# Splitting the accumulated output of a two-layer MoE block kernel into two tensors of 256 columns

## The chip, the cores and the metric

One Trainium2 chip, all 8 cores. Each core runs the same program on one of the 8 batch elements; no core talks to another. The time of a run is the device time of the slowest core in microseconds (us), and the figure given for a kernel is the median of several runs. Profile times count from the first instruction of a core's span.

## The reference

`x` is (8, 512, 512) and `ctx` is (8, 512, 512), in float32. The first half adds a gated cross attention, the second half a gated block of causal attention and a mixture of experts. The cut version, with shapes per batch element:

```
x = x + tanh(g_xattn) * cross_attention(layernorm(x), ctx)      # 16 heads of 32, + b_proj
h = layernorm(x)
r = h + causal_attention(rmsnorm(h, w_ln1))                     # 16 heads, latent keys, rope
y = rmsnorm(r, w_ln2)
probs = softmax(y @ Wgate + expert_bias)                        # 8 experts
top 2 experts of each token, their probabilities normalised to sum 1
expert_e(y) = (silu(y @ Wg[e]) * (y @ Wu[e])) @ Wd[e]           # 512 -> 256 -> 512
x = x + tanh(g_ffn) * (r + shared_expert(y) + sum over the 2 experts of p * expert_e(y))
```

## The kernel before

Every core holds its 512 tokens (`T`) of 512 columns (`C`) in SBUF in four tiles of 128 tokens (`TT`). The program is written out by hand: one instruction stream for each engine, with semaphores between them. SyncE (`sp`) loads weights, ScalarE (`act`) also issues a few stores, GpSimd (`pool`) issues the indirect transfers, and each engine works its own list strictly in order.

The first 280 us are the two attentions and the norms. After that comes the mixture of experts, where the change lies:

- The normalised rows go to a DRAM tensor `rows_of_y`, with 128 rows of zeros behind them. The shared expert is computed for all tokens, and `shared_sum(t)` (line 1218) adds it to the base of a token tile in `x_tok`. ScalarE stores each of the four tiles of `x_tok` to the output as soon as it is ready (lines 810 to 812, semaphore `stored`). These are the base rows.
- The routed experts run over `SLOTS` = 15 blocks of up to 128 (token, expert) pairs: 8 first blocks, one for each expert, and 7 more for experts that have more than 128 tokens. `row_at` holds the token numbers of each block; a place that is not filled points to a row behind the 512th. `out` therefore has 512 + 128 rows, the last 128 written with zeros at the start (lines 613 and 614, semaphore `zeros_out`).
- For block i, `gather(i)` (line 543) fetches the rows by an indirect transfer into one of two buffers `picked`. TensorE turns them (`turn_rows`, line 1631), computes gate and up (lines 1638 and 1648), and with `s_down` (line 1669) the block's 128 x 512 result in PSUM. VectorE multiplies it by the token's share into one of two buffers `row_out` (`take_rows`, line 1211, semaphore `s_taken`). `scatter(i)` (line 553) then adds these 128 rows of 2 KB to `out` by an indirect transfer that accumulates.
- A token has two experts, so two blocks can add to the same row. So a scatter waits for the previous one to have landed (line 552, semaphore `scattered`). `take_rows(i)` waits for `scatter(i - 2)` to have landed, since it writes into that buffer.
- GpSimd's list is gather(0), gather(1), gather(2), gather(3), a wait for `stored`, gather(4), then scatter(0), gather(5), scatter(1), gather(6) and so on to gather(14), which stands behind scatter(9). Scatters 10 to 14 follow with no gather between them, and a last wait for all 15 to have landed (line 574).
- VectorE also splits the weights of each of the first 8 blocks into a main part and a rest. Line 1112 does that, twice per block, from SBUF to SBUF.

Of the kernel before, what the change touches and what calls it, by code (L numbers as in the profile page):

```python
# [5 lines left out]
ALU = mybir.AluOpType  # L6
ACT = mybir.ActivationFunctionType
AX_X = mybir.AxisListType.X
F32 = mybir.dt.float32
# [4 lines left out]
CORES = 8  # L14
P = 128
T, C = 512, 512
HALF = T // 2
KC = C // P
TT = T // P
# [9 lines left out]
SLOTS = 2 * E - 1  # L29
# [35 lines left out]
def program(nc, x, ctx_in, g_xattn, g_ffn, w_k, w_q, w_v, w_p, b_proj, w_ln1, w_bq, w_latent, w_wo, w_ln2,  # L65
            w2_row, w_gate, e_bias, w_experts, angles, rows_of_y, out):
    with ExitStack() as ctx:
        build(nc, ctx, x, ctx_in, g_xattn, g_ffn, w_k, w_q, w_v, w_p, b_proj, w_ln1, w_bq, w_latent, w_wo,
              w_ln2, w2_row, w_gate, e_bias, w_experts, angles, rows_of_y, out)


def build(nc, ctx, x, ctx_in, g_xattn, g_ffn, w_k, w_q, w_v, w_p, b_proj, w_ln1, w_bq, w_latent, w_wo, w_ln2,
# [3 lines left out]
    def sb(name, shape, dt=F32):  # L76
        return ctx.enter_context(nc.sbuf_tensor(name, shape, dt))

    def sem(name):
        return ctx.enter_context(nc.semaphore(name))  # L80
# [31 lines left out]
    x_tok = sb("x_tok", [P, TT, C])  # L112
# [21 lines left out]
    w2_of = sb("w2_of", [P, T])[:]  # L134
# [10 lines left out]
    row_out = [sums[:, 1], sums[:, 2]]  # L145
# [41 lines left out]
    row_at, over_from = sb("row_at", [P, SLOTS], U32), sb("over_from", [P, E - 1], U32)  # L187
# [62 lines left out]
    zeros_out, y_stored = sem("zeros_out"), sem("y_stored")  # L250
    yw_ready, both_ready, rank_sum, rank_read = ctx_turned, ctx_main, ctx_rest, x_turned
    hot_ready, rows_sum, rows_ready, over_ready, route_const = x_main, x_rest, a.k_sum, res_ready, xn_ready
    picked_in, scattered = [sem(f"picked_in{n}") for n in range(2)], sem("scattered")
    s_turned, s_main, s_rest, s_gu_sum = a.q_sum, a.q_main, a.q_rest, a.pv_done
    s_gu_main, s_gu_rest = wk_main, wk_rest
    s_silu_done, s_hidden_done, h_turn = a.v_sum, a.v_ready, a.max_turned
# [4 lines left out]
    down_sum, added = sem("down_sum"), sem("added")  # L261
    stored = sem("stored")
# [5 lines left out]
    def pairs_before(g, n, p=0):  # L268

        return (g * TT + n) * 2 + p  # L270
# [11 lines left out]
    @block.sync  # L282
    def _(sp):
        for n in range(2):
            sp.dma_start(ctx_tok[:, 2 * n:2 * n + 2], ctx_in[:, 2 * n:2 * n + 2]).then_inc(ctx_load[n], 16)
        for n in range(2):
            sp.dma_start(wk_raw[:, 2 * n:2 * n + 2], w_k[:, 2 * n:2 * n + 2]).then_inc(wk_in[n], 16)
        sp.dma_start(x_tok[:], x).then_inc(x_load, 16)
        sp.dma_start(wq_raw[:, 0:2], w_q[:, 0:2]).then_inc(wq_in[0], 16)
        sp.dma_start(v[:], w_v).then_inc(wv_in, 16)  # L290
        sp.dma_start(wq_raw[:, 2:4], w_q[:, 2:4]).then_inc(wq_in[1], 16)
        sp.dma_start(gate_raw[:], w_gate).then_inc(gate_in, 16)
        sp.dma_start(cs, angles).then_inc(angles_in, 16)
        sp.wait_ge(ctx_turned, KC)
        sp.dma_start(wp_raw, w_p).then_inc(wp_in, 16)
        sp.wait_ge(wq_rest, G)
        sp.dma_start(lat_raw[:, 0:2 * KC * P + C], w_latent).then_inc(raw_in[0], 16)
        sp.wait_ge(wp_rest, 1)
        sp.dma_start(bq_raw[0], w_bq[0]).then_inc(raw_in[1], 16)
        sp.wait_ge(kv_rest, 2)  # L300
        sp.dma_start(bq_raw[1], w_bq[1]).then_inc(raw_in[2], 16)


        sp.wait_ge(rope_rest, 4)
        sp.dma_start(wo_raw, w_wo).then_inc(wo_in, 16)


        sp.wait_ge(rope_rest, G + 1)
        sp.dma_start(gu_raw, w_experts[0, :, 0:GU]).then_inc(gu_in, 16)
        sp.dma_start(d_raw, w_experts[0, :, GU:WE]).then_inc(d_in, 16)  # L310

        def load_raw(e):
            sp.dma_start(raw_of(e), w_experts[e + 1], max_dma_last_dim=2048).then_inc(raws_in[e], 16)

        sp.wait_ge(rope_sum, G + 1)
        sp.wait_ge(b.q_sum, G)
        load_raw(4)
        sp.wait_ge(b.score_sum, pairs_before(G, 0))
        sp.dma_start(w2_of, w2_row.partition_broadcast(P)).then_inc(w2_in, 16)
        for e in range(4):  # L320
            load_raw(e)
        sp.wait_ge(b.pv_done, G)
        sp.wait_ge(b.sum_done, TT * G)
        load_raw(5)
        sp.wait_ge(y_stored, 16)
        sp.wait_ge(gu_rest, 1)
        load_raw(6)
        sp.wait_ge(base_ready, TT)
        load_raw(7)

    @block.gpsimd
    def _(pool):
# [205 lines left out]
        def gather(i):  # L538

            slot = (ORDER[i] if i < E else i)  # L540
            if i >= 2:
                pool.wait_ge(s_turned, SEEN + i - 1)
            nc.gpsimd.indirect_dma_start(picked[i % 2], None, rows_of_y,  # L543
                                         bass.IndirectOffsetOnAxis(row_at[:, slot:slot + 1], 0)
                                         ).then_inc(picked_in[i % 2], 16)

        def scatter(i):

            slot = (ORDER[i] if i < E else i)
            pool.wait_ge(s_taken, SEEN + i + 1)  # L550
            if i:
                pool.wait_ge(scattered, 16 * i)
            nc.gpsimd.indirect_dma_start(out, bass.IndirectOffsetOnAxis(row_at[:, slot:slot + 1], 0),  # L553
                                         row_out[i % 2], None, compute_op=ALU.add).then_inc(scattered, 16)

        pool.wait_ge(w2_in, 16)
        for t in range(TT):
            pool.wait_ge(y_turned, t + 1)
            nc.gpsimd.tensor_tensor(y_norm[:, t], y_norm[:, t], w2_of, ALU.mult).then_inc(yw_ready, 1)
        pool.wait_ge(y_stored, 16)  # L560
        pool.wait_ge(zeros_out, 32)
        pool.wait_ge(rows_ready, SEEN + 1)
        gather(0)
        gather(1)
        for i in range(SLOTS):
            if i == 2:
                pool.wait_ge(stored, TT * 16)
            if i + 2 < SLOTS:
                gather(i + 2)
            if i >= 2:  # L570
                scatter(i - 2)
        scatter(SLOTS - 2)
        scatter(SLOTS - 1)
        pool.wait_ge(scattered, 16 * SLOTS)

    @block.scalar
    def _(act):
# [32 lines left out]


        act.wait_ge(zeros_ready, 1)
        for rows_ in (rows_of_y, out):
            act.dma_start(rows_[T:T + P], w2_of).then_inc(zeros_out, 16)
        for n in range(KC):
            act.wait_ge(ctx_turned, n + 1)
            nc.scalar.activation(ctxT[:, 0, n, :], bank[CTX_TURN_BANK[n]], ACT.Copy).then_inc(ctx_main, 1)
# [155 lines left out]
        def s_main_of(i):  # L773

            act.wait_ge(s_turned, SEEN + i + 1)
            if i >= 2:
                act.wait_ge(s_gu_sum, SEEN + i - 1)
            to = pT[i % 2][:, 0] if i < E else pT_whole[i % 2]
            nc.scalar.activation(to, tiles_of(2 + i % 2), ACT.Copy).then_inc(s_main, 1)
# [27 lines left out]
        act.dma_start(rows_of_y[0:T].rearrange("(t p) c -> p t c", p=P), y_norm).then_inc(y_stored, 16)  # L807
        s_gu_mains(1, raw_of(ORDER[1]))
        s_main_of(0)
        for t in range(TT):  # L810
            act.wait_ge(added, t + 1)
            act.dma_start(out[t * P:(t + 1) * P], x_tok[:, t]).then_inc(stored, 16)
        for i in range(SLOTS + 1):
            if i:
                s_silu_of(i - 1)
# [8 lines left out]
    def _(dve):  # L824
# [69 lines left out]
        def rows(s, g):  # L894
            dve.wait_ge(s.max_turned, g + 1)
            if g:
                dve.wait_ge(s.score_sum, pairs_before(g, 0))
            elif s is a:
                dve.wait_ge(zeros_out, 32)
            nc.vector.tensor_tensor(max_row[:].rearrange("p (t c) -> p t c", t=TT),  # L900
                                    bank[TURN_BANK[g]][:, 0:P].unsqueeze(1).broadcast_to([P, TT, P]),
                                    own_row[:].unsqueeze(2).broadcast_to([P, TT, P]), ALU.mult).then_inc(s.row_ready, 1)
# [31 lines left out]
        def later_maxima(s, g, causal):  # L934

            for step in range(2 * TT):
                t, p = TT - 1 - key_tile(g, step // 2, causal), 1 - step % 2
                for h in range(2):
                    maximum(s, g + 1, t, 2 * p + h, RING + h, maxima_before(g + 1, step, h), causal)
                if g == 0 and step == 0:  # L940
                    q_rest_of(s, B_BANK if causal else A_BANK, G - 1)
                if g == 0 and step == 1 and causal:
                    rope_of(G)
                if g and 2 <= step < 6:
                    reciprocal_part(s, g - 1, step - 2, 4)
            rows(s, g + 1)
# [5 lines left out]
        first_of(a, 3, False)  # L952
        dve.wait_ge(mask_ready, 3)
        rows(a, 0)
        for g in range(G - 1):
            later_maxima(a, g, False)
# [248 lines left out]
        def take_rows(i):  # L1205

            slot = (ORDER[i] if i < E else i)
            dve.wait_ge(s_down_sum, SEEN + i + 1)
            if i >= 2:
                dve.wait_ge(scattered, 16 * (i - 1))  # L1210
            nc.vector.tensor_scalar(row_out[i % 2], bank[6 + i % 2], share[:, slot:slot + 1], None,
                                    ALU.mult).then_inc(s_taken, 1)

# [15 lines left out]
        for i in range(SLOTS + 1):  # L1229
# [8 lines left out]
            if i + 1 < E:  # L1238
                rest_of_rows(i + 1)
        take_rows(SLOTS - 1)  # L1240

    @block.tensor
# [552 lines left out]
```

## Time and profile before

| | us |
|---|---|
| median of 3 runs | 409.04 |
| the 3 runs | 407.73 to 409.66 |
| the profiled execution, its device time | 410.47 |
| its slowest core (core 6), first to last instruction | 408.7 |
| the other cores | 401.8 to 407.6 |

The profiled execution took 1.77 us more than the span of its slowest core. TensorE is busy for 89% of that span, GpSimd for 39%. A busy share is a mean over the whole span and does not tell what limits the last 100 us. For that, the chain of work that ended last is read, and the times of single instructions.

### The profile page before, as it was taken

How to read it: one execution, taken by the hardware profiler on the slowest of the kernel's cores; microseconds unless marked ns; L12 is line 12 of the kernel's file. 1: busy time of each engine (PE TensorE's matmuls, PEld its weight loads, DVE VectorE, ACT ScalarE, POOL GpSimd, SP SyncE). 2: the span in 40 equal slices, each digit the busy share in tenths (PEclk: the TensorE clock that was granted, in tenths of full speed). 3: DMA queues.
4: the chain of work that ended last, by engine and by line, in shares of the span. 5: the costliest groups of instructions: out<-in, count | busy, mean ns of one | idle time of the engine just before them, and what ended most of it. 6: DMA issues, size and time to landing. Idle time of an engine off the chain costs nothing.

```text
span 408.7 us, 6853 instructions; the slowest of 8 cores (401.8 to 408.7 us)
## 1 busy us (share of the span) xinstructions
PE 363.4 (89%) x2793; PEld 225.4 (55%) x2793; DVE 217.0 (53%) x410; ACT 152.2 (37%) x235; POOL 161.3 (39%) x176
## 2 busy tenths in 40 slices
PE   2689999999999788999999999899969999999940
PEld 1566664343444576777555555467836777555410
DVE  1385665697833855563445455675865786211210
ACT  1446134566655114112334444244403664222100
POOL 1246750016185117226334733646030464444331
PEclk9999999999999999999999999999995999999995
DMA  7990220001100000000650000199787354555432
GB/s 143 284 307 15 77 104 2 1 2 35 71 2 0 0 2 1 2 2 17 215 184 2 2 2 2 33 324 282 263 258 257 64 87 86 100 105 93 61 37 40
DMA packets 13887, 36.38 MB, mean 89 GB/s; under 512 B 1312, under 2 KB 1312, under 8 KB 12960
## 3 DMA queue, kind: packets, MB, share of 16 engines
q1 hardware_dynamic: 8864, 25.18, 20.3%
q0 software_dynamic: 3600, 8.14, 11.5%
q10 hardware_dynamic: 1392, 2.62, 1.7%
q8 instruction: 22, 0.36, 0.4%
q14 instruction: 9, 0.07, 0.1%
HBM read 29.39 MB, written 6.55 MB: 88 GB/s over the span
## 4 chain that ended last, share of the span: by engine, by line
PE 54%; DMA 22%; DVE 8%; issue 6%; POOL 6%; ACT 3%; SPq 0%; POOLq 0%; DVEq 0%; ACTq 0%
DMA out<-sums,row_at 17%; PE banks L53 14%; PE banks L1296 11%; PE banks L1304 8%; PE banks L1391 6%; PE banks L1378 5%; PE banks L1400 4%; DMA prob<-in_W_k 3%; DMA v<-rows_of_y,row_at 2%; PE banks L1648 2%; PE banks L1308 1%; POOL arena L361 1%; DVE neg_max L886 1%; ACT prob L658 1%; POOL prob L470 1%
## 5 line engine op out<-in xcount | busy, mean ns | idle before, releaser
L886 DVE TENSOR_REDUCE neg_max<-banks 128x1 f32<-128x512 f32 (+3 forms) x128 | 69.1, 585 | 41.8 <-PE banks L1308 26.9
L658 ACT ACTIVATE prob<-banks 128x1024 f32<-128x1024 f32 (+3 forms) x64 | 54.3, 862 | 66.2 <-PE banks L1296 66.0
L1304 PE MATMUL banks<-qk 32*128 32x512 f32 (+2 forms) x384 | 60.3, 395 | 0.2
L1296 PE MATMUL banks<-qk 32*128 32x512 f32 (+2 forms) x384 | 50.3, 392 | 3.5 <-DVE neg_max L886 1.7
L1296 PEld LDWEIGHTS banks<-qk 32*128 32x128 f32 x384 | 27.7, 183 | 37.2 <-issue 20.1
L53 PE MATMUL banks<-xT,arena 128*128 128x512 f32 (+1 forms) x180 | 41.1, 382 | 1.8 <-ACT v L588 1.1
L553 POOL DMA_INDIRECT out<-sums,row_at x15 | 24.4, 1626 | 45.4 <-DMA out<-sums,row_at 39.1
L1304 PEld LDWEIGHTS banks<-qk 32*128 32x128 f32 x384 | 33.5, 183 | 6.1 <-DVE neg_max L886 3.6
L53 PEld LDWEIGHTS banks<-xT,arena 128*128 128x128 f32 x180 | 31.4, 188 | 9.1 <-ACT v L588 1.9
L1648 PE MATMUL banks<-arena 128*128 128x512 f32 x96 | 31.4, 471 | 1.4 <-DVE arena L1196 1.4
L470 POOL TENSOR_SCALAR_AFFINE_SELECT prob<-prob 128x256 f32<-128x256 f32 x32 | 14.4, 455 | 42.0 <-ACT prob L658 41.8
L543 POOL DMA_INDIRECT v<-rows_of_y,row_at x15 | 16.9, 1127 | 32.8 <-DVE share L1186 15.3
L1391 PE MATMUL banks<-prob,ones 128*32 128x512 f32 (+3 forms) x256 | 28.8, 522 | 0.9 <-POOL prob L470 0.9
L1378 PE MATMUL banks<-prob,v 128*32 128x512 f32 (+3 forms) x256 | 28.9, 524 | 0.4 <-POOL prob L470 0.4
L1669 PE MATMUL banks<-raws,v 128*128 128x512 f32 (+1 forms) x60 | 28.3, 594 | 0.6 <-ACT v L793 0.6
L1638 PE MATMUL banks<-raws,spare 128*128 x56 | 26.3, 592 | 0.0
L1400 PE MATMUL banks<-arena,oT 128*128 128x512 f32 x96 | 23.6, 398 | 2.9 <-DVE oT L931 2.9
L911 DVE RECIPROCAL o_norm<-sums 128x128 f32<-128x128 f32 (+1 forms) x18 | 21.8, 1211 | 7.4 <-ACT sums L687 7.4
L1648 PEld LDWEIGHTS banks<-arena 128*128 128x128 f32 x96 | 19.8, 215 | 8.2 <-issue 2.9
L1203 DVE TENSOR_TENSOR o_norm<-banks,o_norm 128x256 f32<-128x256 f32 x15 | 6.4, 425 | 33.5 <-ACT o_norm L786 33.5
L389 POOL TENSOR_TENSOR o_norm<-sums,o_norm 128x512 f32<-128x512 f32 x6 | 7.8, 1306 | 41.2 <-DVE o_norm L911 41.2
L1400 PEld LDWEIGHTS banks<-arena,oT 128*128 128x128 f32 x96 | 17.6, 188 | 9.9 <-DVE oT L931 3.7
(213 smaller groups left out, 632.0 us busy)
## 6 DMA issues: line engine op xcount, KB each, us to landing
raws<-in_experts SPq DMA_DIRECT2D x8, 1536.0 KB, 15.3
stage<-in_Wq SPq DMA_DIRECT2D x2, 1024.0 KB, 6.0
stage<-in_ctx SPq DMA_DIRECT2D x2, 512.0 KB, 6.9
prob<-in_W_k SPq DMA_DIRECT2D x2, 512.0 KB, 13.0
x_tok<-in_x SPq DMA_DIRECT2D x1, 1024.0 KB, 15.7
stage<-in_W_q SPq DMA_DIRECT2D x2, 512.0 KB, 19.9
v<-in_W_v SPq DMA_DIRECT2D x1, 1024.0 KB, 19.9
stage<-in_W_proj SPq DMA_DIRECT2D x1, 1024.0 KB
```

Of the source, the lines that this page charges most:

```text
L53: last = pe.matmul(out, stationary(a, k), moving(b, k), start=(n == 0), stop=(n == 3 * len(chunks) - 1))
L553: nc.gpsimd.indirect_dma_start(out, bass.IndirectOffsetOnAxis(row_at[:, slot:slot + 1], 0), row_out[i % 2], None, compute_op=ALU.add).then ...
L658: nc.scalar.activation(prob[:, k % 2, 2 * p:2 * p + 2, q0:], banks[:, 2 * p:2 * p + 2, at:at + T - q0], ACT.Exp, scale=(D2 if causal else ...
L886: nc.vector.tensor_reduce(neg_max_of[:, h:h + 1, t], bank[at][:, 0:(t + 1) * P if causal else T], AX_X, ALU.max, negate=True).then_inc(s.m ...
L1296: return pe.matmul(to, *terms[n], start=(n == 0), stop=(n == len(terms) - 1))
L1304: return pe.matmul(to[:, 0:width], *terms[n], start=(n == 0), stop=(n == len(terms) - 1 and not causal), skip_group_check=causal)
L1378: last = pe.matmul(bank[PV_BANK][head(h), first:], v[:, k, c:c + HD], prob[:, place % 2, h, first:], start=(place == 0), stop=(place == TT ...
L1391: last = pe.matmul(bank[SUM_BANK][head(h), first:], ones[:], prob[:, place % 2, h, first:], start=(place == 0), stop=(place == TT - 1), sk ...
L1400: product = pe.matmul(bank[out_bank[t]], oT[:, a_, g, t * P:(t + 1) * P], w[:, b_, g, :], start=(g == 0 and n == 0), stop=(g == G - 1 and ...
L1638: last = pe.matmul(bank[i % 2], pT_whole[i % 2][:, k], raws[:, bass.ds(starts[i - E], WE)][:, 2 * k * I:2 * (k + 1) * I], start=(k == 0), ...
L1648: last = pe.matmul(bank[i % 2], pT[i % 2][:, a_, k], w_[:, b_, 2 * k * I:2 * (k + 1) * I], start=(k == 0 and n == 0), stop=(k == KC - 1 an ...
L1669: last = pe.matmul(bank[6 + i % 2], sT[i % 2][:, j], raw[:, GU + j * C:GU + (j + 1) * C], start=(j == 0), stop=(j == IC - 1))
```

## The change

The output becomes two DRAM tensors of (640, 256), one for the left and one for the right 256 columns; the host puts them side by side. Each block is added by two indirect transfers of 128 rows of 1 KB, one to each tensor, each with its own semaphore `scattered[side]`. A side's transfer waits for the same side's transfer of the previous block. `take_rows` waits for both sides. The base rows of all four tiles go out in one transfer for each side after the last `shared_sum`, and the zero rows of `out` in one for each side. The wait for the last transfers moves from GpSimd's list to the end of SyncE's list, with a wait for `stored` ahead of it.

```diff
-    picked_in, scattered = [...], sem("scattered")
+    picked_in, scattered = [...], [sem(f"scattered{n}") for n in range(2)]
...
         load_raw(7)
+        sp.wait_ge(stored, 32)
+        for side in range(2):
+            sp.wait_ge(scattered[side], 16 * SLOTS)
...
             pool.wait_ge(s_taken, SEEN + i + 1)
-            if i:
-                pool.wait_ge(scattered, 16 * i)
-            nc.gpsimd.indirect_dma_start(out, bass.IndirectOffsetOnAxis(row_at[:, slot:slot + 1], 0),
-                                         row_out[i % 2], None, compute_op=ALU.add).then_inc(scattered, 16)
+            for side in range(2):
+                if i:
+                    pool.wait_ge(scattered[side], 16 * i)
+                nc.gpsimd.indirect_dma_start(out[side], bass.IndirectOffsetOnAxis(row_at[:, slot:slot + 1], 0),
+                                             row_out[i % 2][:, side * C // 2:(side + 1) * C // 2], None,
+                                             compute_op=ALU.add).then_inc(scattered[side], 16)
...
-        pool.wait_ge(zeros_out, 32)
+        pool.wait_ge(zeros_out, 48)
...
-                pool.wait_ge(stored, TT * 16)
+                pool.wait_ge(stored, 32)
...
         scatter(SLOTS - 1)
-        pool.wait_ge(scattered, 16 * SLOTS)
...
-        for rows_ in (rows_of_y, out):
-            act.dma_start(rows_[T:T + P], w2_of).then_inc(zeros_out, 16)
+        for rows_, width in ((rows_of_y, C), (out[0], C // 2), (out[1], C // 2)):
+            act.dma_start(rows_[T:T + P], w2_of[:, 0:width]).then_inc(zeros_out, 16)
...
-        for t in range(TT):
-            act.wait_ge(added, t + 1)
-            act.dma_start(out[t * P:(t + 1) * P], x_tok[:, t]).then_inc(stored, 16)
+        act.wait_ge(added, TT)
+        for side in range(2):
+            act.dma_start(out[side][0:T].rearrange("(t p) c -> p t c", p=P),
+                          x_tok[:, :, side * C // 2:(side + 1) * C // 2]).then_inc(stored, 16)
...
-                dve.wait_ge(zeros_out, 32)
+                dve.wait_ge(zeros_out, 48)
...
             dve.wait_ge(s_down_sum, SEEN + i + 1)
-            if i >= 2:
-                dve.wait_ge(scattered, 16 * (i - 1))
+            for side in range(2):
+                if i >= 2:
+                    dve.wait_ge(scattered[side], 16 * (i - 1))
...
-    out = nc.dram_tensor("out_0", (T + P, C), F32, kind="ExternalOutput").ap()
+    out = [nc.dram_tensor(f"out_{n}", (T + P, C // 2), F32, kind="ExternalOutput").ap() for n in range(2)]
```

## Rows read from the trace of the kernel before

**Rows 1.** The page: the chain by line, and the scatters' group.

```profile
DMA out<-sums,row_at 17%; PE banks L53 14%; PE banks L1296 11%; PE banks L1304 8%; PE banks L1391 6%; PE banks L1378 5%; PE banks L1400 4%; DMA prob<-in_W_k 3%; DMA v<-rows_of_y,row_at 2%; PE banks L1648 2%; PE banks L1308 1%; POOL arena L361 1%; DVE neg_max L886 1%; ACT prob L658 1%; POOL prob L470 1%
...
L553 POOL DMA_INDIRECT out<-sums,row_at x15 | 24.4, 1626 | 45.4 <-DMA out<-sums,row_at 39.1 <-DVE sums L1211 3.3 <-issue 3.0
```

**Rows 2.** The chain that ended last, core 6: start us, us, what.

```profile
321.23 5.57 DMA out<-sums,row_at
...
326.84 0.76 issue
...
395.03 4.79 DMA out<-sums,row_at
...
399.87 0.71 issue
400.58 1.55 POOL out L553
```

**Rows 3.** VectorE in order of time, line 1211: start us, us [idle before].

```profile
320.19 0.75 DVE L1211 TENSOR_SCALAR sums<-banks,share 128x512 f32<-128x512 f32 x1
...
325.34 0.74 DVE L1211 TENSOR_SCALAR sums<-banks,share 128x512 f32<-128x512 f32 x1
...
379.32 0.75 DVE L1211 TENSOR_SCALAR sums<-banks,share 128x512 f32<-128x512 f32 x1 [0.88 <-PE banks L1669]
...
385.13 0.75 DVE L1211 TENSOR_SCALAR sums<-banks,share 128x512 f32<-128x512 f32 x1 [0.88 <-PE banks L1669]
...
390.50 0.75 DVE L1211 TENSOR_SCALAR sums<-banks,share 128x512 f32<-128x512 f32 x1 [0.88 <-PE banks L1669]
...
394.38 0.75 DVE L1211 TENSOR_SCALAR sums<-banks,share 128x512 f32<-128x512 f32 x1 [3.12 <-DMA out<-sums,row_at]
```

**Rows 4.** Lines 553 and 543: ns min/median/max, and issue to landing.

```profile
L553 POOL DMA_INDIRECT out<-sums,row_at x15: 1547/1582/2356, 321.2 to 400.6; - x15
...
DMA to landing us min/median/max: 4.7/4.8/5.6
...
L543 POOL DMA_INDIRECT v<-rows_of_y,row_at x15: 947/994/1945, 297.8 to 374.6; - x15
...
DMA to landing us min/median/max: 3.7/4.4/9.9
```

**Rows 5.** DMA, 400 to 408.7 us: busy tenths in 40 slices; packets, MB, share; landing.

```profile
DMA  0000000000009405599897000000000000000000
...
q0 software_dynamic: 144, 0.26, 24.7%
...
out<-sums,row_at POOLq DMA_INDIRECT x1, 4.7
```

**Rows 6.** GpSimd in order of time.

```profile
317.01 0.95 POOL L543 DMA_INDIRECT v<-rows_of_y,row_at  x1 [5.22 <-PE banks L1631]
321.23 2.36 POOL L553 DMA_INDIRECT out<-sums,row_at  x1 [3.26 <-DVE sums L1211]
...
329.49 1.95 POOL L543 DMA_INDIRECT v<-rows_of_y,row_at  x1 [0.30 <-issue]
```

**Rows 7.** VectorE in order of time, line 1112.

```profile
320.86 1.22 DVE L1112 TENSOR_TENSOR arena<-raws,arena 128x1024 fp32r<-128x1024 f32 x1
...
329.34 1.23 DVE L1112 TENSOR_TENSOR arena<-raws,arena 128x1024 fp32r<-128x1024 f32 x1 [0.52 <-ACT arena L771]
```

**Rows 8.** TensorE in order of time, line 1631.

```profile
331.10 0.60 PE L1631 MATMUL banks<-ident,v 128*128 128x128 f32 x4
```

**Rows 9.** The page's DMA issues: count, KB each, us to landing.

```profile
rows_of_y<-prob ACTq DMA_DIRECT2D x1, 1024.0 KB, 8.1
...
out<-w_of ACTq DMA_DIRECT2D x1, 256.0 KB, 14.0
```

**Rows 10.** Lines 812 and 900: ns min/median/max, first and last start us.

```profile
L812 ACTq DMA_DIRECT2D out<-x_tok x4: 338/348/781, 304.4 to 309.4; - x4
...
L900 DVE TENSOR_TENSOR max_row<-banks,own_row x8: 691/692/693, 53.9 to 247.5; 128x512 fp32r<-128x512 f32 x8
```

More of the change, by code:

```diff
@@ L252, in build @@
     hot_ready, rows_sum, rows_ready, over_ready, route_const = x_main, x_rest, a.k_sum, res_ready, xn_ready
-    picked_in, scattered = [sem(f"picked_in{n}") for n in range(2)], sem("scattered")
+    picked_in, scattered = [sem(f"picked_in{n}") for n in range(2)], [sem(f"scattered{n}") for n in range(2)]
     s_turned, s_main, s_rest, s_gu_sum = a.q_sum, a.q_main, a.q_rest, a.pv_done
@@ L1793 @@
             core_ids=list(range(CORES)))
-    return np.stack([r.results[core]["out_0"][0:T] for core in range(CORES)])
+    return np.stack([np.concatenate([r.results[core][f"out_{n}"][0:T] for n in range(2)], axis=1) for core in range(CORES)])
```

## The prediction

> **What bounds the kernel now.** I read the page's chain first. Its largest line is no computation: 17% of the span is the landing of line 553's scatters, and GpSimd stands idle 39.1 us ahead of them, waiting for the scatter before [rows 1]. The chain in order of time shows where that begins. From 321.23 us to the end it holds nothing but scatters: issue, landing, 0.7 to 0.8 us until the next starts [rows 2]. The 15 starts run from 321.23 to 400.58, so a mean of 5.67 us each, and the last step is 5.55. Against that I set the rate at which blocks are finished, line 1211's starts [rows 3]: 5.15 us apart at first, 5.81 later. So in the first blocks the scatters fall behind. Block 13 is taken at 390.50 + 0.75 = 391.25 but is scattered only at 395.03. Block 14's take even waits 3.12 us for a buffer. The tail behind TensorE's work is therefore a backlog of scatters. The last lands at 400.58 + 4.7 = 405.3 (its data ends in slice 21 of 0.2175 us, at 404.8, [rows 5]), and 3.4 us of closing follow to the span's 408.7.
>
> **What a scatter is made of.** GpSimd spends 1.58 us writing the request, the landing comes 4.8 us after the start [rows 4], and the next start 0.75 us after the landing. For the last one the slices show data from about 402.6 to 404.8, of which slices 15 to 21, 1.5 us, are the dense part; in all, 144 packets take 24.7% of 16 engines for 8.7 us, 0.24 us each, or 1.9 us on each engine for its 8 data packets [rows 5].
>
> **The change part by part.**
>
> A half scatter on GpSimd. It still names 128 rows. The nearest rows are the scatter's 1.58 and the gather's 0.99, both of 128 rows of 2 KB [rows 4]. I take 1.58, since the rows and the accumulation stay; 0.99 is the lower end, and the first scatter's 2.36 the upper.
>
> Its landing. Half the bytes. Below, nothing is saved (4.8); above, half of the 1.9 us of packet time (3.85). I take half of the dense part, 0.75, off: 4.0. The Trainium skill, "DMA: Bandwidth & Descriptors", section "Anatomy of one DMA", gives about 2.0 us fixed plus bytes / 436e3 for such a transfer, so that a half would save only 0.30 us. By that estimate the landing is 4.5 and the sum below ends at 403.17, not 402.17. The trace cannot decide it, as no accumulating transfer of 1 KB rows is in it.
>
> GpSimd's list per block. A gather and two halves, each with the 0.30 us gap that an instruction has when its wait is already over [rows 6]: (0.99 + 0.30) + 2 x (1.58 + 0.30) = 5.05 us up to block 9, 3.76 after it. Before, it was one landing plus the start, 5.55. A side's own chain needs 4.0 + 0.75 = 4.75. So GpSimd's list sets 5.05, just under the takes' 5.15, and then well under 5.81. What remains of the first scatter's slow start (0.7 us) is made up by block 8, and from there a scatter starts 0.29 us after its take (as scatter 0 did: 320.94 to 321.23, [rows 3, 6]).
>
> The end. Left half of block 13: 391.25 + 0.29 = 391.54; its right half 1.88 later, 393.42. Left half of block 14: it must wait for 391.54 + 4.0 + 0.75 = 396.29, and its take, done at 395.13 even as it stands, is earlier. Right half: 396.29 + 1.88 = 398.17, landing at 402.17. Against 405.3 that is 3.1 us gained.
>
> The gathers. Each now stands behind two halves. Gather 5 would start at 321.23 + 2.36 + 0.30 + 1.88 = 325.77 and land 4.4 later [rows 4] at 330.2, with TensorE turning it at 331.10 [rows 8]: 0.9 us of cover, which no later gather uses up as long as GpSimd's 5.05 stays under 5.15. If the cover goes, each microsecond late is a microsecond of TensorE, which has no slack afterwards. I cost it at nothing and keep up to 1 us for the range.
>
> The base rows. Their store now begins for all tiles at 309.4, where the last tile's began [rows 10]. A store of 1 MB landed in 8.1 us while the weights streamed [rows 9], so at about 318. GpSimd waits for it ahead of gather 4, which started at 317.01 and has until 319.6 before scatter 0 is moved [rows 6]. Hidden; twice the packets could make it 1 us late. ScalarE issues two instead of four and loses nothing.
>
> The zeros are one short issue more on ScalarE in the first microseconds. They land in 14.0 us [rows 9], and VectorE's wait for them stands ahead of line 900's first at 53.9 [rows 10]. Nothing. VectorE's second wait in `take_rows` is for the right half two blocks back. Block 4's would land near 348.1 (342.2 + 1.88 + 4.0), and block 6 is taken at 320.19 + 6 x 5.15 = 351.1. Nothing.
>
> The last wait on SyncE. SyncE has nothing else behind its last load. Whether GpSimd's part of the 3.4 us of closing can run earlier is not shown; I take 0, and up to 1 us gained for the range.
>
> **Sum.** 410.47 - 3.1 = 407.4 for the profiled execution. That execution is 1.43 above the median, so 405.9 in runs like those shown.
>
> **Rivals.**
>
> (a) The landing is mostly fixed. The two sides then each keep nearly the old chain. At 4.4 us, midway and what a gather takes, a side's pace is 5.15, still enough to catch up by block 13; block 14's left half starts at 396.69 and its right half, from 398.57, lands at 402.97, a gain of 2.3: 406.7. At 4.8 the left chain is the old one, 400.58 for block 14, its right half starts 1.88 later and lands at 407.26: 2.0 us slower, 411.0. It turns to a loss within 2.0 / 15 = 0.13 us of 4.8, since 14 steps and the last landing all carry the difference. For it: of the landing's 4.8 us only 1.5 is dense data. Against: those 1.5 us are data. The fit of "Anatomy of one DMA" in the Trainium skill speaks for the first of the two, near 4.5.
>
> (b) GpSimd is held up by VectorE. The gather at 329.49 took 1.95 instead of 0.99, starting 0.15 us into a line 1112 of 1.23; scatter 0's 2.36 began 0.37 into one of 1.22 [rows 6, 7]. So a request that starts within such an operation waits for its end. There are two per block while weights are split: 2.45 of 5.15 us. Hit at random, a start loses 0.48 x 0.61 = 0.29 us, three starts 0.87, and GpSimd's cycle is 5.9, over 5.15. Over four blocks it falls 3 us behind; less the gathers' 0.9 of cover, TensorE loses about 2: 407.9. The same page, section "SWDGE vs HWDGE vs iDMA", says that VectorE's two-port mode locks GpSimd out of the SBUF state that it writes requests to; the trace agrees, with the 1.95. Against it: followed one by one, the new starts fall just behind or 0.25 to 0.35 us ahead of these operations, and the two are at nearly the same period. That is thin.
>
> (c) GpSimd's list becomes the bound for good, which is the rival on the other side. At 2.36 per half the cycle is 1.29 + 2 x 2.66 = 6.61, over 5.81: block 10 at 387.3, block 14 at 408.6, its right half at 411.3, landing at 416.0: 10.7 us slower, 419.7. It loses from about 2.0 us per half. For it: two requests now stand where one stood. Against: 1.58 is the median and 1.55 the least of 15.
>
> **How the numbers follow.** The forecast 0.53, (a) near 4.4 0.12, (a) at 4.8 0.10, (b) 0.15, (c) 0.07, the rest near no change. The measurement tells 0.5%, 2.05 us, from no change. Faster by more: most of the forecast (0.49), over half of the first (a) (0.07), a little of (b): 0.58. Slower by more: (c), half of the second (a), a little else: 0.13. The rest 0.29. The forecast's own range is 403.5 (a request of 0.99, or an earlier closing) to 407.0 (landing 4.3, a store 1 us late). The range given reaches on over (b) to 409.2 and leaves out the second (a) and (c).
>
> **What would show it.** Thirty groups of line 553 at about 1.6 us in pairs 1.9 apart; landings near 4.0; GpSimd's wait for the scatters gone between blocks 8 and 12 and its idle time ended by VectorE's line 1211; TensorE's first takes still 5.15 apart. Wrong would be landings over 4.6, halves over 1.9 us, or TensorE waiting for gathers between 330 and 350.

## The result, and the profile after

| | median us | ratio to the kernel before, 95% interval |
|---|---|---|
| changed kernel, first comparison | about 404.5 (0.9888 x 409.06) | 0.9888 (0.9863 to 0.9913) |
| changed kernel, run once more beside the experiments | 404.05, before 408.96 | 0.9865 (0.9835 to 0.9896) |

The change makes the kernel 1.1 to 1.4% faster, 4.6 to 4.9 us, where 3.1 was forecast. In the first comparison some executions had cores at a lower TensorE clock; they are left out, and the profile shown here is that of the second one, whose eight cores ran alike (spans 399.0 to 402.3 us). Its slowest core is core 6.

The page of the changed kernel, the chain by engine and the scatters' group (line 557 now, 30 instead of 15):

```profile
PE 73%; DVE 9%; DMA 5%; POOL 5%; issue 3%; ACT 3%; POOLq 0%; ACTq 0%; SPq 0%; DVEq 0%
...
L557 POOL DMA_INDIRECT out<-sums,row_at x30 | 47.6, 1587 | 20.7 <-DVE sums L1217 11.6
```

In [rows 1] GpSimd's idle time ahead of the scatters was 45.4 us, 39.1 of it for the scatter before. Now it is 20.7, and the largest part is the wait for VectorE's take (`take_rows`). The scatters' landings are gone from the chain but for the last step. In order of time it ends so (start us, us, what):

```profile
386.92 1.73 PE banks L1675 x4
...
388.67 0.76 DVE sums L1217
...
389.70 3.76 DMA out<-sums,row_at
...
393.50 0.71 issue
394.21 1.55 POOL out L557
395.76 1.85 POOLq L67
```

This answers to [rows 2]: TensorE's work reaches to 388.65, then come the take of block 13, one landing and the last block's two halves. The view puts the second half, 396.06 to 397.61, down to line 67, the end of GpSimd's program. It stops there, as it stopped at the last request in [rows 2]; the last landing and what follows it come on top. GpSimd in order of time shows the halves:

```profile
315.14 0.95 POOL L546 DMA_INDIRECT v<-rows_of_y,row_at  x1 [4.43 <-DMA out<-x_tok]
319.35 2.36 POOL L557 DMA_INDIRECT out<-sums,row_at  x1 [3.26 <-DVE sums L1217]
322.02 1.56 POOL L557 DMA_INDIRECT out<-sums,row_at  x1 [0.30 <-issue]
323.88 1.02 POOL L546 DMA_INDIRECT v<-rows_of_y,row_at  x1 [0.30 <-issue]
325.21 1.59 POOL L557 DMA_INDIRECT out<-sums,row_at  x1 [0.30 <-issue]
...
330.29 1.65 POOL L557 DMA_INDIRECT out<-sums,row_at  x1 [0.30 <-issue]
...
361.68 1.57 POOL L557 DMA_INDIRECT out<-sums,row_at  x1 [1.02 <-DMA out<-sums,row_at]
...
366.91 1.57 POOL L557 DMA_INDIRECT out<-sums,row_at  x1 [0.48 <-DVE sums L1217]
...
389.70 1.55 POOL L557 DMA_INDIRECT out<-sums,row_at  x1 [1.97 <-DVE sums L1217]
391.55 1.55 POOL L557 DMA_INDIRECT out<-sums,row_at  x1 [0.30 <-issue]
394.21 1.55 POOL L557 DMA_INDIRECT out<-sums,row_at  x1 [1.11 <-DMA out<-sums,row_at]
396.06 1.55 POOL L557 DMA_INDIRECT out<-sums,row_at  x1 [0.30 <-issue]
```

But for the first, a half costs GpSimd 1.55 to 1.65 us on this core, as a whole one did. Up to block 7 its list is full: a request starts 0.30 after the one before, once 0.57. From block 9 (366.91) to block 13 a left half starts when its take is done. So the backlog of [rows 2, 3] is gone there; only block 14's left half (394.21) waits for a landing again. Line 557's landings, least, median and most, against [rows 4]:

```profile
L557 POOL DMA_INDIRECT out<-sums,row_at x30: 1546/1552/2358, 319.4 to 396.1; - x30
...
DMA to landing us min/median/max: 3.6/3.8/5.0
```

To see where the time went I measured four stretches on all eight cores of each profile, as means: first to last scatter's start, the last one's landing, the closing (from that landing to the end of the span), and their sum. The times of the starts are those of GpSimd's list, the landing is the last completion count of the last transfer. The forecast's terms are those of its own sum.

| | first to last start | last landing | closing | sum |
|---|---|---|---|---|
| before | 79.37 | 4.65 | 3.43 | 87.46 |
| forecast | 76.94 | 4.0 | 3.4 | 84.3 |
| changed kernel | 76.60 | 3.71 | 2.38 | 82.68 |

The sum is 4.78 us shorter, which is the whole of the measured gain. The part ahead of the first scatter did not get shorter: from the first gather to the first scatter it is 20.5 us before and 20.8 after.

### The profile page after: what moved, and what is told of

It is laid out like the page before. It is cut to its first block, busy times and chain, and to the rows that moved or that the text cites. A ratio compares the mean times of both kernels' runs of the same rounds, so it can differ in the third digit from the quotient of the medians.

```text
span 416.4 us, 6868 instructions; the slowest of 8 cores (395.6 to 416.4 us)
## 1 busy us (share of the span) xinstructions
PE 379.9 (91%) x2793; PEld 233.8 (56%) x2793; DVE 216.8 (52%) x410; ACT 152.0 (36%) x235; POOL 187.0 (45%) x191
## 3 DMA queue, kind: packets, MB, share of 16 engines
q10 hardware_dynamic: 2016, 2.62, 1.8%
## 4 chain that ended last, share of the span: by engine, by line
PE 72%; DVE 9%; POOL 5%; DMA 5%; issue 3%; ACT 3%; POOLq 0%; ACTq 0%; SPq 0%; DVEq 0%
PE banks L53 14%; PE banks L1302 11%; PE banks L1310 8%; PE banks L1675 7%; PE banks L1644 6%; PE banks L1397 6%; PE banks L1384 5%; PE banks L1654 5%; PE banks L1406 4%; DMA stage<-in_ctx 2%; PE banks L1637 2%; DMA out<-sums,row_at 2%; DMA v<-rows_of_y,row_at 1%; PE banks L1314 1%; POOL arena L364 1%
## 5 line engine op out<-in xcount | busy, mean ns | idle before, releaser
L557 POOL DMA_INDIRECT out<-sums,row_at x30 | 49.4, 1646 | 30.9 <-DVE sums L1217 23.8
L1654 PE MATMUL banks<-arena 128*128 128x512 f32 x96 | 32.9, 487 | 2.0 <-DVE arena L1201 2.0
L1675 PE MATMUL banks<-raws,v 128*128 128x512 f32 (+1 forms) x60 | 34.2, 700 | 0.6 <-ACT v L797 0.6
L546 POOL DMA_INDIRECT v<-rows_of_y,row_at x15 | 17.8, 1186 | 31.7 <-DVE share L1191 15.3
L1644 PE MATMUL banks<-raws,spare 128*128 x56 | 31.9, 699 | 0.0
L1654 PEld LDWEIGHTS banks<-arena 128*128 128x128 f32 x96 | 20.8, 227 | 9.4 <-issue 3.6
L916 DVE RECIPROCAL o_norm<-sums 128x128 f32<-128x128 f32 (+1 forms) x18 | 21.8, 1211 | 7.4 <-ACT sums L691 7.4
```

The lines of the kernel that those rows point to most:

```text
L557: nc.gpsimd.indirect_dma_start(out[side], bass.IndirectOffsetOnAxis(row_at[:, slot:slot + 1], 0), row_out[i % 2][:, side * C // 2:(side + ...
L1644: last = pe.matmul(bank[i % 2], pT_whole[i % 2][:, k], raws[:, bass.ds(starts[i - E], WE)][:, 2 * k * I:2 * (k + 1) * I], start=(k == 0), ...
L1654: last = pe.matmul(bank[i % 2], pT[i % 2][:, a_, k], w_[:, b_, 2 * k * I:2 * (k + 1) * I], start=(k == 0 and n == 0), stop=(k == KC - 1 an ...
L1675: last = pe.matmul(bank[6 + i % 2], sT[i % 2][:, j], raw[:, GU + j * C:GU + (j + 1) * C], start=(j == 0), stop=(j == IC - 1))
```

## The experiments

All stretches below are means over eight cores, measured in the same way.

**The changed kernel again.** No edit.

> The changed kernel once more, unedited, for a profile whose cores run alike. From the first scatter's start to the end of the span the four even cores of the first profile took 82.6 to 83.0 us, against 86.8 to 88.3 before, so 4.5 us less. If all of the gain lies there (theory), this profile shows the same 82.8 on every core, 3.7 from the last start to its landing and 2.4 after it, and a time 4.5 us under the kernel before. If part of it lies ahead of the first scatter (rival: fewer stores beside the second gather), the first gather to the first scatter is shorter than before by a microsecond or more.

Measured: 404.05 us against 408.96, and 82.5 to 83.0 us from the first scatter to the end on every core. The gain lies behind the first scatter. The rival's shorter first stretch is not there.

**The last wait back on GpSimd.**

```diff
-        sp.wait_ge(stored, 32)
-        for side in range(2):
-            sp.wait_ge(scattered[side], 16 * SLOTS)
...
         scatter(SLOTS - 1)
+        for side in range(2):
+            pool.wait_ge(scattered[side], 16 * SLOTS)
```

> The changed kernel with the wait for the last scatters put back to the end of GpSimd's list. Theory: the closing behind the last landing is 2.4 us because GpSimd's own end runs while the last transfer lands; with the wait back it is 3.4, and the kernel is 1.0 us slower than the changed one. Rival: the closing does not depend on the engine that waits, but on the size of the last transfer; then it stays 2.4 and the time the same.

Measured: 406.33 us, ratio 0.9922 (0.9895 to 0.995), so 2.3 us slower than the changed kernel, not 1.0. Nothing differs ahead of the closing (76.65 and 3.78). The closing is 4.72 instead of 2.38, where 3.4 was expected. The engine that waits matters, and by more than the theory said; and with the wait on GpSimd the closing is 1.28 longer than in the kernel before, although it waits in the same place. The reason shows in line 67, the end of each engine's program. In the kernel before, on GpSimd (count, duration in ns, start us):

```profile
L67 POOLq COMPARE_BRANCH  x1: 41/41/41, 405.3 to 405.3; - x1
L67 POOLq DRAIN  x1: 3008/3008/3008, 405.5 to 405.5; - x1
```

In this run:

```profile
L67 POOLq COMPARE_BRANCH  x1: 41/41/41, 399.3 to 399.3; - x1
L67 POOLq DRAIN  x1: 4233/4233/4233, 399.5 to 399.5; - x1
```

In the changed kernel:

```profile
L67 POOLq DRAIN  x1: 6812/6812/6812, 395.3 to 395.3; - x1
...
L67 SPq COMPARE_BRANCH  x1: 33/33/33, 400.0 to 400.0; - x1
```

GpSimd closes with a drain, the last long instruction of its program. Behind its own wait it starts only after the last landing and takes 3.01 us with 15 scatters and 4.23 with 30. It has the same length on all eight cores of each of these two runs. With the wait on SyncE it starts ahead of the last landing, even before the last half is written, so its 6.8 us hold other work too: SyncE is done at 400.0, and the drain ends at 395.3 + 6.8 = 402.1, 2.1 us after.

**The kernel before, with only that wait moved.**

```diff
         load_raw(7)
+        sp.wait_ge(stored, TT * 16)
+        sp.wait_ge(scattered, 16 * SLOTS)
...
-        pool.wait_ge(scattered, 16 * SLOTS)
```

> The kernel before with one edit: the wait for the last scatter stands at the end of SyncE's list instead of GpSimd's. Theory: 1.0 us faster than before (0.25%), closing 2.4 instead of 3.4, everything up to the last landing as before. Rival (size of the last transfer): nothing changes.

Measured: 407.2 us, ratio 0.994 (0.9917 to 0.9963), 1.8 us faster than before, not 1.0. The closing is 1.76 instead of 3.43, where 2.4 was expected; the other stretches are 79.26 and 4.52, the old ones. This edit alone is over a third of the gain.

```profile
L67 POOLq DRAIN  x1: 6235/6235/6235, 399.0 to 399.0; - x1
```

The drain ends at 399.0 + 6.2 = 405.2, 1.5 us after the landing at 403.7. With 30 scatters it was 2.1.

**Both halves in one chain.**

```diff
             for side in range(2):
-                if i:
-                    pool.wait_ge(scattered[side], 16 * i)
+                for other in range(2):
+                    if i and not side:
+                        pool.wait_ge(scattered[other], 16 * i)
```

> The changed kernel, but a block's left half waits for both halves of the block before, so the two halves are one chain again. Theory (two chains are what pays): a chain step is 1.88 + 3.8 + 0.75 = 6.4 us, over the 5.15 and 5.81 of the takes, so the first to the last left half takes 14 x 6.4 = 90 us instead of 75 and the kernel is about 10 us slower than before. Rival (the smaller transfer is what pays): faster than before by some 2 us still.

Measured: 421.88 us, ratio 1.0307 (1.027 to 1.0344), so 13 us slower than before, where about 10 was expected. First to last start is 94.55, of which the left halves make 92.7: 6.6 us a step, 6.34 in the tail. GpSimd's list, core 2:

```profile
399.04 1.55 POOL L558 DMA_INDIRECT out<-sums,row_at  x1 [2.98 <-DMA out<-sums,row_at]
400.89 1.55 POOL L558 DMA_INDIRECT out<-sums,row_at  x1 [0.30 <-issue]
405.37 1.55 POOL L558 DMA_INDIRECT out<-sums,row_at  x1 [2.93 <-DMA out<-sums,row_at]
```

The smaller transfers without the two chains lose 13 us, since a step now holds two requests and a landing. That the chains are independent is what pays.

**Two chains of whole blocks.** The odd blocks are left out of the output that is returned, and SyncE fills the second tensor from the input's rows long before, so that only one tensor gets the base rows.

```diff
-            for side in range(2):
-                if i:
-                    pool.wait_ge(scattered[side], 16 * i)
-                nc.gpsimd.indirect_dma_start(out[side], bass.IndirectOffsetOnAxis(row_at[:, slot:slot + 1], 0),
-                                             row_out[i % 2][:, side * C // 2:(side + 1) * C // 2], None,
...
+            side = i % 2
+            if i >= 2:
+                pool.wait_ge(scattered[side], 16 * (i // 2))
+            nc.gpsimd.indirect_dma_start(out[side], bass.IndirectOffsetOnAxis(row_at[:, slot:slot + 1], 0),
+                                         row_out[side], None, compute_op=ALU.add).then_inc(scattered[side], 16)
```

> Two chains without halves: even blocks are added to one tensor of 512 columns, odd blocks to a second one, each by one transfer of 2 KB rows, each chain waiting for its own scatter two blocks before. It leaves out the odd blocks from the output that is returned, and the second tensor starts from the input's rows, loaded long before. Theory (independent chains remove the backlog; a half's shorter landing only matters at the end): landing 4.7 to 4.8 as before, every scatter 0.29 us behind its take, the last one issued at once, so that the last landing comes 5.0 us after the last take, against 7.4 in the changed kernel: about 2.5 us faster than the changed kernel. Rival (the smaller transfer pays): no faster than the kernel before but for the closing's 1.0 us.

Measured: 401.95 us, ratio 0.9822 (0.9796 to 0.9847). From the first scatter to the end 79.45, so 3.2 us less than in the changed kernel, where 2.5 was expected; most of the rest is the closing, 1.76 with 15 scatters. The stretches show this on every core (79.1 to 79.7 against 82.5 to 83.0); the times alone do not, as the interval meets that of the changed kernel run again. VectorE and GpSimd at the end, core 2:

```profile
395.29 0.75 DVE L1214 TENSOR_SCALAR sums<-banks,share 128x512 f32<-128x512 f32 x1 [2.00 <-PE banks L1672]
```

```profile
393.56 1.55 POOL L558 DMA_INDIRECT out<-sums,row_at  x1 [3.82 <-DVE sums L1214]
396.31 1.55 POOL L558 DMA_INDIRECT out<-sums,row_at  x1 [1.21 <-DVE sums L1214]
```

The last scatter starts 0.27 us after its take, with no wait for the one before. Whole transfers, landing in 4.63 us, do as well as halves for the backlog. The half landing is not needed for the gain; the second chain is. Two chains of halves are a form of it that gives the whole output without adding up two tensors.

**Three quarters and one quarter of the columns.**

```diff
+CUTS = (0, 384, 512)
...
-                                             row_out[i % 2][:, side * C // 2:(side + 1) * C // 2], None,
+                                             row_out[i % 2][:, CUTS[side]:CUTS[side + 1]], None,
...
-    out = [nc.dram_tensor(f"out_{n}", (T + P, C // 2), F32, kind="ExternalOutput").ap() for n in range(2)]
+    out = [nc.dram_tensor(f"out_{n}", (T + P, CUTS[n + 1] - CUTS[n]), F32, kind="ExternalOutput").ap() for n in range(SIDES)]
```

> The changed kernel with 384 and 128 columns instead of 256 and 256: landings of 1.5 KB and 0.5 KB rows, which no run has shown. With 4.8 us for 2 KB and 3.8 for 1 KB, a landing that is linear in the row would be 4.3 and 3.3; by a fixed part of 2 us plus bytes at 436 GB/s the three would differ by only 0.15 us per 0.5 KB. If requests cost by their rows, both take GpSimd 1.55. Time: within 0.7 us of the changed kernel.

Measured: 404.52 us, ratio 0.9883 (0.9859 to 0.9908), no different from the changed kernel. The span from the first scatter to the end is 83.21; the last landing is shorter (3.23), but the closing is longer, 2.79 (last section). GpSimd at the end, core 0:

```profile
389.74 1.55 POOL L559 DMA_INDIRECT out<-sums,row_at  x1 [1.97 <-DVE sums L1219]
...
394.82 1.55 POOL L559 DMA_INDIRECT out<-sums,row_at  x1 [1.68 <-DMA out<-sums,row_at]
```

The 1.5 KB rows let the next start come after 5.08 us, so they landed in 4.3 with the 0.75 from landing to start. The 0.5 KB rows landed in 3.23 (mean of the last ones). With 3.71 and 4.65 for 1 and 2 KB, a landing grows about evenly with the row, 0.95 us per KB. Both requests cost 1.55.

**Four quarters.** The same edit as above, with four tensors, transfers and semaphores per block:

```diff
-CUTS = (0, 384, 512)
-SIDES = 2
+CUTS = (0, 128, 256, 384, 512)
+SIDES = 4
```

> Four tensors of 128 columns, four transfers per block, for the rival in which GpSimd's list becomes the bound. At 1.55 + 0.30 us each, a gather and four quarters are 1.29 + 7.4 = 8.7 us per block up to block 9, then 7.4: the first to the last block takes 10 x 8.7 + 4 x 7.4 = 116.6 us instead of 75, and the kernel is about 40 us slower. If a request's price goes by its bytes (0.8 us for a quarter), the cycle is 5.7 and the time within 2 us of the changed kernel.

Measured: 455.69 us, ratio 1.1129, 46 us slower. First to last start is 124.35, or 118.8 without the last block's three further quarters (5.55), where 116.6 was expected. Line 559's requests (ns), GpSimd's idle time ahead of them (us, times), their landings, and who waited, core 4 (total us, times, longest):

```profile
L559 POOL DMA_INDIRECT out<-sums,row_at x60: 1546/1547/2482, 321.1 to 447.3; - x60
...
  issue: 17.7, 58
...
DMA to landing us min/median/max: 3.2/3.3/6.1
```

```profile
DVE sums L1219 <- DMA out<-sums,row_at: 39.1, 13, 6.8
...
PEld banks L1639 <- DMA v<-rows_of_y,row_at: 27.4, 10, 4.6
```

A quarter costs GpSimd as much as a whole. Ahead of 58 of the 60 requests it stood idle for 0.3 us only and waited for nothing. Its list is now the bound, and TensorE waits for gathers that stand behind it. So the bound of rival (c) can be reached, here with four requests per block; three were not tried.

**Base rows by tile.**

```diff
-        act.wait_ge(added, TT)
-        for side in range(2):
-            act.dma_start(out[side][0:T].rearrange("(t p) c -> p t c", p=P),
-                          x_tok[:, :, side * C // 2:(side + 1) * C // 2]).then_inc(stored, 16)
+        for t in range(TT):
+            act.wait_ge(added, t + 1)
+            for side in range(2):
+                act.dma_start(out[side][t * P:(t + 1) * P],
+                              x_tok[:, t, side * C // 2:(side + 1) * C // 2]).then_inc(stored, 16)
```

> The changed kernel with the base rows stored as before, a tile at a time as it is ready, but in two halves, so eight transfers. Theory: no change (within 0.3 us of the changed kernel), since the first scatter waits for its take and not for the store. Rival (the joined store keeps traffic off the second gather): gathers 1 and 2 land later, the first scatter starts up to 1 us later after the first gather.

Measured: 405.1 us, ratio 0.9891 (0.9869 to 0.9912), and 82.73 us from the first scatter to the end. From the first gather to the first scatter 20.9. No change. Core 6:

```profile
316.18 0.94 POOL L546 DMA_INDIRECT v<-rows_of_y,row_at  x1 [4.66 <-PE banks L1638]
320.38 2.36 POOL L557 DMA_INDIRECT out<-sums,row_at  x1 [3.27 <-DVE sums L1218]
```

The joined store does hold gather 4 in the changed kernel (315.14, "DMA out<-x_tok" above), here TensorE does; scatter 0 waits for its take in both.

**Six requests fewer on GpSimd.** Six small loads at the start of the kernel go to SyncE, behind its load of W_proj.

```diff
         sp.dma_start(wp_raw, w_p).then_inc(wp_in, 16)
+        for dst, src in ((tgx[:, 0:1], g_xattn.partition_broadcast(P)), (tgf[:, 0:1], g_ffn.partition_broadcast(P)),
...
+            sp.dma_start(dst, src).then_inc(small_in, 16)
...
-                for dst, src in ((tgx[:, 0:1], g_xattn.partition_broadcast(P)), (tgf[:, 0:1], g_ffn.partition_broadcast(P)),
...
-                    pool.dma_start(dst, src).then_inc(small_in, 16)
```

> The changed kernel with the six small loads of GpSimd (line 359 of the kernel before) issued by SyncE instead, behind the load of W_proj. GpSimd's closing drain ended 1.52 us after the last landing with 15 scatters, 2.14 with 30 and 3.36 with 60, 0.041 per request. Theory (the drain counts every request that GpSimd made): six fewer end it 0.25 us earlier, 1.9 after the landing. Rival (only the indirect ones count, or the order of the landings): 2.14 as before. The time moves by less than can be told from no change, and the rest of the chain not at all.

Measured: ratio 0.9867 (0.9767 to 0.9967), which cannot be told from the changed kernel. The drain ends 1.88 us after the last landing on every core, where it was 2.14 to 2.17: 0.26 less. At the 0.041 us per request that the runs with 15, 30 and 60 scatters give (last section), six fewer make 0.25. So plain loads from the start of the kernel count in the drain as scatters do. Core 0, where the last transfer landed at 400.38 and the drain ends at 395.9 + 6.4 = 402.3:

```profile
L67 POOLq DRAIN  x1: 6359/6359/6359, 395.9 to 395.9; - x1
L67 SPq COMPARE_BRANCH  x1: 33/33/33, 400.5 to 400.5; - x1
```

**The same, with late takes in halves.** VectorE takes blocks 13 and 14 as two instructions of 256 columns, each with its own count (LATE is SLOTS - 2).

```diff
-            pool.wait_ge(s_taken, SEEN + i + 1)
             for side in range(2):
+                pool.wait_ge(s_taken, SEEN + i + 1 + (i - LATE + side if i >= LATE else 0))
...
-            nc.vector.tensor_scalar(row_out[i % 2], bank[6 + i % 2], share[:, slot:slot + 1], None,
-                                    ALU.mult).then_inc(s_taken, 1)
+            for at in ((slice(0, C // 2), slice(C // 2, C)) if i >= LATE else (slice(0, C),)):
+                nc.vector.tensor_scalar(row_out[i % 2][:, at], bank[6 + i % 2][:, at], share[:, slot:slot + 1], None,
+                                        ALU.mult).then_inc(s_taken, 1)
```

> A version meant to beat the changed kernel: the edit of the run before, and VectorE takes blocks 13 and 14 in two halves, so that the left half of block 13 is scattered when it is taken. A take of 0.75 us becomes two of about 0.40. Block 13's left half starts 0.35 us earlier after TensorE's last product of the block, block 14's left half with it, and the last landing too: 0.35 us, and 0.25 of the drain, so 0.6 us in all, 0.15%, too little for the timing alone; the spans from the first scatter to the end show it, 82.1 against 82.7. Rival: two takes cost more than one and the left half gains nothing.

Measured: ratio 0.987 (0.9767 to 0.9972); from the first scatter to the end 82.26 against 82.68. Of the 0.6 us expected 0.4 is there: 0.26 from the drain and 0.16 to 0.21 from the takes. The timing can't tell it from the changed kernel.

## Why the prediction was right, and where it was not

*What bounds the kernel.* Right. The tail was a backlog of scatters in one chain, which the two experiments on chains show from both sides: one chain of halves is slower by 13 us, two chains of whole blocks are faster still.

*A half scatter on GpSimd.* Right: 1.55, with 1.58 taken. The price does not go by the bytes: rows of 0.5, 1 and 1.5 KB cost the same, and the whole 2 KB ones 1.55 to 1.58. That it goes by the 128 rows is not shown, as no run has another number of them.

*Its landing.* Mis-sized: 3.7 to 3.8 us, with 4.0 taken. Of the 1.9 us of packets the upper bound took half, and 0.94 was saved, nearly that bound. The fit of the Trainium skill, "DMA: Bandwidth & Descriptors", section "Anatomy of one DMA", would have saved 0.30; the runs disagree. From 2 KB to 0.5 KB rows, 196,608 bytes fewer, a landing falls by 1.42 us. By that slope these accumulating transfers move at 138 GB/s, not 436, and the measurement decides. Rival (a) is refuted with it.

*GpSimd's list and the catching up.* Right: full to block 7, behind its take from block 9. First to last start was 76.60 for a forecast of 76.94. TensorE's waits between 322 and 391 us name no gather on any core, so the 0.9 us of cover held. Rival (b) was small: a few of the first blocks' left halves took 1.59 and 1.65 on core 6, and up to 1.78 on core 1, instead of 1.55; the first one took 2.36, as before. That hangs on where the requests fall. The right halves of the first blocks start 0.2 to 0.4 us ahead of one of VectorE's weight operations (line 1117 now) and take 1.55 to 1.56; the left ones, which the prediction put there or just behind one, start up to 0.34 us before its end. In the run with the halves in one chain they fall elsewhere, and on core 2 one that started 0.31 us into such an operation took 2.34. The prediction set the Trainium skill's sentence on VectorE's two-port mode (same page, "SWDGE vs HWDGE vs iDMA") beside this and said that the trace agrees. The trace agrees with the hold-up alone: lines 1112 and 1117 are TENSOR_TENSOR operations, and no row tells in which mode VectorE ran them.

*The base rows, the zeros, VectorE's second wait at nothing.* Right; the store was tried by itself. It landed up to 4.6 us after its issue, not 8.1. VectorE did wait once for a landing on four of the eight cores, 0.9 us each; first to last start is 76.5 to 76.7 us on all of them.

*The last wait on SyncE: "I take 0, and up to 1 us gained for the range".* This is the step that failed. The move shortens the closing by 1.7 us in the old kernel and by 2.34 in the new one. And a term was missing beside it: 15 more requests lengthen GpSimd's drain by 1.23 us where it stands behind the wait. In the changed kernel the two make the closing 1.06 shorter (3.43 to 2.38). Without the move the change gained 87.46 - 85.15 = 2.3 us of these stretches (2.6 by the medians), less than the 3.1 forecast, in spite of the shorter landing. So the time, 404.05 to 404.5 for a forecast of 405.9, came near for a reason that was only partly the stated one. Two closing terms that it did not have, 1.28 us longer for the requests and 2.34 shorter for the move, cancel in part, and that is luck. Of the 1.7 us between 3.1 and 4.8 that the forecast missed, 1.02 is the closing (3.4 - 2.38), 0.29 the last landing (4.0 - 3.71) and 0.34 the starts (76.94 - 76.60).

## What to carry to other kernels

Where accumulating transfers wait for each other, look for the second independent chain first; a smaller transfer helps only as far as its landing does, and every split adds a full request to the issuing engine and to its closing drain. Cost the end of the program by engine: a wait that no later work needs belongs on an engine with little to close, so that the busy one's closing runs under the last transfer. Before splitting once more, add up the issuing engine's list per step against the step of the engine that should be the bound, here 5.05 against 5.15.

## What the runs showed of the hardware

GpSimd's closing drain grows with the number of requests that it issued, those at the start of the kernel too. Begun after the last landing it took 3.01 us with 15 scatters and 4.23 with 30, 0.082 for each more. Begun ahead of the landing it ended 1.52, 2.14 and 3.36 us behind it with 15, 30 and 60, 0.041 for each more, and 1.88 with 30 and six plain loads fewer. So with the wait on SyncE a further request costs about half as much; which part of the drain the last transfer covers, no row shows.

The number is not all. With three quarters and one quarter of the columns, also 30 scatters, the drain ended 2.56 us behind the last landing (2.40 to 2.62 over the cores). On core 0 SyncE is done at 399.9 and the drain ends at 395.1 + 7.4 = 402.5:

```profile
L69 POOLq DRAIN  x1: 7405/7405/7405, 395.1 to 395.1; - x1
L69 SPq COMPARE_BRANCH  x1: 33/33/33, 399.9 to 399.9; - x1
```

There the two last landings are 0.67 to 0.87 us apart, where they are 1.6 to 2.1 apart with equal halves. Counted from the first of the two, the drain's end is nearly the same on all cores, 3.26 to 3.35 us. That it is still busy with the landing before is a guess that fits; no run tried it.
